# Ten one-hot lookups instead of eight, and a new order of the later stages, in a recommendation tower

### Which function is being tuned?

```python
e = jnp.stack([tbl_0[ids[:, 0]], ..., tbl_25[ids[:, 25]]], axis=1)      # (512, 26, 128), float32
sd = jnp.einsum('bfd,bd->bf', e, dense)
ss = jnp.einsum('bfd,bgd->bfg', e, e)
pairs = ss[:, iu, ju]                                                  # 325 pairs, i < j
h = jnp.concatenate([dense, sd, pairs, dense], axis=1)                 # 607 columns
h = jnp.maximum(h @ W_top1 + b_top1, 0.0)                              # 512
h = jnp.maximum(h @ W_top2 + b_top2, 0.0)                              # 256
y = h @ W_top3
```

### What does the change do?

`LOOKUP` gets fields 22 and 23, so ten fields are looked up by one-hot products and 16 are gathered. Since the number of groups follows from that, a chunk's gathers now go in four groups of four instead of five of three and four. The model's costs in `schedule` are new, and the list of the later sections too: the Gram of chunk 2 comes ahead of chunk 0's second layer, that of chunk 3 ahead of chunk 1's, and each Gram from chunk 1 on needs all turns of its own chunk.

```diff
-LOOKUP = [3, 4, 7, 8, 11, 19, 20, 21]
+LOOKUP = [3, 4, 7, 8, 11, 19, 20, 21, 22, 23]
...
-    cost = {"lookup": 3.5, "gram": 0.8, "pairs": 0.3, "dense1": 0.9, "layer1": 2.6, "layer2": 0.9, "layer3": 0.4}
+    cost = {"lookup": 5.4, "gram": 1.9, "pairs": 0.4, "dense1": 0.9, "layer1": 2.7, "layer2": 0.9, "layer3": 0.5}
...
-    order, clock, done = [], 7.0, 0
+    order, clock, done = [], 9.0, 0
 
     def ready(n):
-        return 5.0 + 1.04 * (n // GROUPS * NG + GROUP_AT[n % GROUPS + 1])
+        return 5.0 + 1.27 * (n // GROUPS * NG + GROUP_AT[n % GROUPS + 1])
...
     main += grams(0, 0, PARTS) + grams(1, 0, PARTS // 2) + [("dense1", 0), ("pairs", 0)] + grams(1, PARTS // 2, PARTS)
-    main += [("layer1", 0), ("pairs", 1), *layer2(0), ("dense1", 1), ("layer3", 0), ("layer1", 1)]
-
-    main += grams(2, 0, PARTS)
-    main += [*layer2(1), ("dense1", 2), ("pairs", 2), ("layer3", 1), ("layer1", 2), ("dense1", 3)]
-    main += grams(3, 0, PARTS)
-    main += [*layer2(2), ("pairs", 3), ("layer3", 2), ("layer1", 3), *layer2(3), ("layer3", 3)]
-    needed = {("gram", 1, 0): 2 * GROUPS}
-    needed |= {("layer1", 1): 3 * GROUPS, ("dense1", 3): 4 * GROUPS}
+    main += [("layer1", 0), ("pairs", 1)] + grams(2, 0, PARTS) + [*layer2(0), ("dense1", 1), ("layer3", 0), ("layer1", 1)]
+    main += [("pairs", 2)] + grams(3, 0, PARTS) + [*layer2(1), ("dense1", 2), ("layer3", 1), ("layer1", 2)]
+    main += [("dense1", 3), *layer2(2), ("pairs", 3), ("layer3", 2), ("layer1", 3), *layer2(3), ("layer3", 3)]
+    needed = {("gram", c, 0): (c + 1) * GROUPS for c in range(1, CHUNKS)}
```

### What does the profiler show before the change?

The page is one execution under the profiler, slowest core; times in us unless marked ns, Lnnn a source line. Parts: engine busy times, 40 slices in busy tenths (PEclk is TensorE's granted clock), DMA queues, the critical chain, the costliest instruction groups (busy, mean ns, idle before and its releaser), DMA issues.

```text
span 117.5 us, 3367 instructions
## 1 busy us (share of the span) xinstructions
PE 92.3 (78%) x1460; PEld 74.1 (63%) x1460; DVE 70.3 (60%) x104; ACT 52.9 (45%) x80; POOL 73.2 (62%) x76
## 2 busy tenths in 40 slices
PE   5918996971999696878950799879975899939992
PEld 2305874641778575666740799677965789839890
DVE  5239999909998999896309203926221964118222
ACT  4049859549689879944420030211510415400311
POOL 1777687777777778677767767777777771000000
PEclk9996899999589999999999559999999999985999
DMA  3799999998999999312212112112112111000000
GB/s 70 187 238 244 224 223 227 209 221 192 238 224 255 222 254 249 111 45 59 59 50 60 56 52 64 47 50 63 49 50 71 46 49 46 6 0 6 0 0 1
DMA packets 7318, 13.27 MB, mean 113 GB/s; under 512 B 2368, under 2 KB 3520, under 8 KB 7304
## 3 DMA queue, kind: packets, MB, share of 16 engines
q1 hardware_dynamic: 5000, 8.34, 31.9%
q0 software_dynamic: 2304, 4.72, 15.4%
HBM read 13.05 MB, written 0.00 MB: 111 GB/s over the span
## 4 chain that ended last, share of the span: by engine, by line
PE 37%; DMA 26%; DVE 21%; issue 8%; SPq 3%; ACT 2%; DVEq 0%
DMA want<-ids_lookup 26%; PE gram L353 12%; PE wide L386 7%; DVE hot L555 7%; PE ring L405 6%; DVE flipped L591 5%; DVE low L542 4%; PE ring L315 3%; PE wide L376 2%; PE ring L362 2%; PE wide L332 2%; PE wide L333 2%; DVE gram_rows L577 2%; DVE featT L626 2%; SPq L257 1%
## 5 line engine op out<-in xcount | busy, mean ns | idle before, releaser
L287 POOL DMA_INDIRECT rows<-tbl,idx x72 | 73.0, 1015 | 24.0 <-issue 21.4
L332 PE MATMUL wide<-hot,high 125*128 125x512 f32 x64 | 27.8, 435 | 9.6 <-DVE low L542 6.5
L555 DVE TENSOR_TENSOR hot<-want,rowid 125x512 fp32r<-125x512 int32 x48 | 30.6, 694 | 4.9 <-DMA want<-ids_lookup 4.9
L333 PE MATMUL wide<-hot,low 125*128 125x512 f32 x64 | 26.9, 421 | 0.0
L332 PEld LDWEIGHTS wide<-hot,high 125*128 125x128 f32 x64 | 13.0, 204 | 15.6 <-issue 11.6
L353 PE MATMUL gram<-featT 128*32 128x26 f32 x1024 | 13.6, 202 | 9.4 <-issue 4.9
L353 PEld LDWEIGHTS gram<-featT 128*32 128x32 f32 x1024 | 11.8, 118 | 11.7 <-issue 7.4
L577 DVE COPY gram_rows<-gram 128x416 f32<-128x416 f32 x4 | 2.4, 592 | 21.6 <-PE gram L353 21.6
L333 PEld LDWEIGHTS wide<-hot,low 125*128 125x128 f32 x64 | 13.2, 206 | 2.4
L450 ACT ACTIVATE high<-table 125x1024 fp32r<-125x1024 f32 (+1 forms) x9 | 8.6, 962 | 9.2 <-DMA table<-tbl 8.3
L626 DVE COPY featT<-ring 128x384 f32<-128x384 f32 (+1 forms) x11 | 10.3, 941 | 3.2 <-PE ring L315 3.2
(11 more groups left out here) (32 smaller groups left out, 55.5 us busy)
## 6 DMA issues: line engine op xcount, KB each, us to landing
table<-tbl SPq DMA_DIRECT2D x8, 448.0 KB
want<-ids_lookup SPq DMA_DIRECT2D x8, 256.0 KB, 7.5
rows<-tbl,idx POOLq DMA_INDIRECT x72, 6.8
wp<-w_pairs SPq DMA_DIRECT2D x3, 234.0 KB
w2s<-w SPq DMA_DIRECT2D x2, 256.0 KB, 8.8
wd<-w_dense SPq DMA_DIRECT2D x2, 256.0 KB, 8.7
table<-tbl SPq DMA_DIRECT2D x8, 52.0 KB
dense_rows<-dense SPq DMA_DIRECT2D x1, 256.0 KB, 8.8
```

Source lines behind the costliest of these rows:

```text
L287: pool.indirect_dma_start(rows[:, c % ROWBUFS, f, :], None, tables[GATHER[f]], bass.IndirectOffsetOnAxis(ap=idx[:, c, f:f + 1], axis=0),). ...
L332: nc.tensor.matmul(wide[q % 2][:], high[0:RP, q % 2, k, :], mov, start=(k == 0), stop=False)
L333: nc.tensor.matmul(wide[q % 2][:], low[0:RP, q % 2, k, :], mov, start=False, stop=(k == KL - 1)).then_inc(hot_used, 1)
L555: nc.vector.tensor_tensor(hot[0:RP, n % HOT, :], want[0:RP, q, :], rowid[0:RP, k:k + 1].to_broadcast([RP, B]), ALU.is_equal).then_inc(hot_ ...
```

### How long did it take before?

| | before |
|---|---|
| measured times, us | 118.49, 119.41, 121.29 |
| the profiled execution: time, span, us | 119.38, 117.5 |
| mean granted TensorE clock | 0.927 |
| busy: TensorE, VectorE, ScalarE, GpSimd, us | 92.3, 70.3, 52.9, 73.2 |
| moved by DMA | 13.27 MB, 7,318 packets |
| last lookup copied into `featT`, first Gram product | 55.7 us, 56.0 us |

### What was expected?

It took VectorE with the table loads to bound the lookup half, and TensorE's work and idle time the second: 66.6 + 44.2 + 8 = 118.8 us of span, about 120.5 us of time, range 116.5 to 124.

### Faster or slower?

Change in run time: +9.2%.

The kernel after takes 129.65 us (129.18 to 130.92) against 120.1 us before (the median of four; a fourth run of 120.79 us has come to the three of the table): 1.0916 times as long, interval 1.076 to 1.107. It is 9 per cent slower, where 120.5 us had been forecast.

A forecast was written before the change was run, and what follows sets the result against it.

The forecast's parts named there:

- 55.7 + 10.9 = 66.6 us: End of the lookup half: two more lookups, paced by VectorE with the table loads, put the first Gram product at 66.6 us.
- The price of the pair: In the lookup half: two more lookups cost 10.9 us, wholly on the path.
- a gain of 4.4 us: Second half: 27 fewer gathered blocks to transpose there, 16 instead of 43, make 4.4 us less TensorE work.
- the wait at 3 us: Chunk 3's first group, ahead of the second Gram: 52nd gather at 72.5 us, wanted at about 71; some 3 us new waiting.
- The strongest way to slower: Second half: TensorE, its queue in order, stands before each of chunk 3's four groups; idle stays 11 us, giving 123.5 us.
- 52.2 us forecast: Second half, from the first Gram on: 44.2 us of TensorE work plus 8 us idle, against 61.8 us before.
- The waits around the flip: Second half: a whole Gram or dense layer before the pairs needing each flip hides the 1.8 us transposes and stands around them.
- its estimate of 8 us idle: Second half: TensorE's idle time put at 8 us instead of 13.2, an estimate.
- 44.2: Second half: TensorE's work after the change, in us, against 48.6 before, with 4.4 us less transposing.

### Why was the prediction wrong?

**The main cause.** TensorE takes its work in one fixed order, and the new order puts all turns of chunk 2 (the transposes of its gathered fields) ahead of the first Gram. The last of them needs the 48th gather, which lands at 70.6 us at GpSimd's pace, whatever the lookups do (the turn began at 69.8 to 70.7 us in all four kernels traced with it in that place); so the first Gram, which needs none of chunk 2, starts at 71.5 us instead of 56.0. Moving just the three last turns of chunk 2 ahead of the first Gram, in a kernel with ten lookups and the old order, took it from 120.1-121.0 us to 128.6 us, and its first Gram from 62.9 to 71.3 us. The other way round, putting every turn of the new order behind its gather took the kernel after from 129.65 to 124.04 us, and its first Gram to 63.3 us. The turns stand there because the model in `schedule` takes them to be ready: its line `5.0 + 1.27 * ...` gives 66.0 us for the 48th gather and 20.2 us for the 12th, whose turns could start at 70.7 and 25.5 us.

**The first half was forecast by the wrong limit.** The prediction put the first Gram at 55.7 + 10.9 = 66.6 us, by VectorE's pace in the lookups. The price of the pair was right: with and without the two extra lookups, in the same order, the last lookup ends 10.5 us apart. The lookups' last product in the kernel after, at 67.3 us, also lies near 66.6, but that is luck: the first eight lookups can run 3.7 us faster than in the profile before, and a stand of 5.0 us, which the prediction did not have, gave that back. What failed is the step that took the end of the lookups for the start of the Gram. The prediction said of chunk 2's turns that they "come during the longer lookup stage" and booked that as a gain of 4.4 us. Its own arithmetic shows that the last of them doesn't: gathers 1.25 us apart with the 72nd issued by 97.5 us put the 48th at 97.5 - 24 x 1.25 = 67.5 us, ahead of its landing, and later than 66.6. It saw TensorE, whose queue is in order, wait for a gather that isn't there yet only at the 52nd, one group too late, and so priced the wait at 3 us behind the first Gram instead of in front of everything. Of the 9.4 us that the span missed by (128.2 against 118.8), 4.9 lie in this half and 4.5 in the second.

**The strongest way to slower was the right mechanism at the wrong place.** It named TensorE standing at turns paced by gathers, but at chunk 3's four groups, at 123.5 us. In the kernel after TensorE stands at none of chunk 3's turns; it stands 5.0 us at chunk 0's third group and 3.0 us at chunk 2's last.

**The early stand of 5.0 us costs nothing by itself.** It delays the lookups, whose last products end at 67.3 us. With this stand alone taken away (one turn behind each lookup, chunk 2's still ahead of the first Gram) they ended at 63.4 us, but the first Gram stayed at 70.9 and the time at 129.4 us: the time was spent waiting for the 48th gather instead.

**The second half: 52.2 us forecast, 56.7 measured.** The waits around the flip, VectorE's turning and folding of a Gram, went down as forecast: TensorE's idle time other than the stalls inside the Grams fell from 8.0 us (12.9 - 4.9) to 3.1 us (10.8 - 7.7). But these stalls, for which the profile shows no wait, grew. From the waits of TensorE, from the first Gram on, first the kernel before and then after (us in total, times, longest):

```profile
PE gram L353 <- issue: 4.9, 3, 2.0
```

```profile
PE gram L349 <- issue: 7.7, 5, 2.4
```

The prediction had no price for that row, so its estimate of 8 us idle was short by 2.8. The work was also 45.9 us instead of 44.2. The second layers are 1.3 us of that (10.8 us against 9.5 before): two of the four ran at a granted clock of 0.50, shortly behind a stall, where one had done so before. The sum itself was also rounded down: 118.8 us and the 1.9 us by which the time lay above the span before make 120.7, not 120.5.

**What the rest of the change is worth.** Two fields fewer to gather, in four groups instead of five, won 5.4 us (114.67 against 120.07 us, with the two lookups left out); the two lookups gave 5.9 us of it back. So ten lookups in the old order took 120.1 and 121.0 us, the time before, which is about what the prediction said for the whole change. The new list of Grams and layers, with turns behind their gathers, still took 124.0 us, 3 to 4 us more than the old list. From the first Gram on its stalls inside the Grams take 7.8 against 5.7 us, and TensorE's work 45.3 against 43.6 us, at a granted clock of 0.94 against 0.97. Whether the list makes these longer, or only happens to put the stalls at worse places, is not settled; the turns of the two are not at the same places either. Also open is why the first eight lookups ran 3.7 us faster with 16 gathered fields, where no stand lay among them, than in the profile before (split of the eighth table at 45.5 against 49.2 us). At the fourth table the two are already 3.2 us apart (24.3 against 27.5): there VectorE waited 2.81 us, before, for indices that took 10.1 us to land, where none took more than 6.9 with ten fields in the old order. Why they took so long is not shown.

### What carries over to other kernels?

Where one engine's work is a fixed list, go through the list item by item and set beside each the time at which its input lands, as a trace shows it and not a formula (66.0 against 70.6 us here); an item that comes ahead of its input stops all that stands behind it, and a later item that needs none of it pays. A shorter wait ahead of such an item brings nothing, as the kernel with its early stand taken away shows (129.4 against 129.65 us). When two streams are traded against each other, here gathers against lookups, price each by leaving it out in the same order: 5.4 and 5.9 us.

### What did the runs show of the hardware?

Many small matmuls in a row stall without a wait that the profile shows. The stalls inside the Grams last 0.9 to 2.4 us, but for one of 0.23, and without that one lie, in the kernels before and after, 127, 380, 381, 381 or 632 matmuls apart, near multiples of 127; 64 extra matmuls at the start moved them by 64. 127 matmuls with their weight loads are 254 instructions. The Trainium skill, page "Runtime: NRT & Kernel Launch", section "Instruction fetch mechanics", says that an engine's instructions are brought in blocks of 256 and that crossing a boundary is mostly hidden. The spacing agrees; if the stalls are this loading, it is not hidden here, where the rows show up to 2.43 us at one of them inside the Grams, whose 128 matmuls and weight loads pass in 1.8 us. The transfers speak for it. Late in each trace, when the gathers are through, the only traffic until the output is single transfers of 16 KB, the size of an instruction packet by the page of the kernel after (11 packets, 0.18 MB). In the kernel after some of them begin at 91.2, 102.0 and 105.4 us, and TensorE goes on from its stalls at 93.57, 104.46 and 108.19 us, 2.4, 2.5 and 2.8 us later. In all nine traces each of the 18 stalls in this part, 0.23 to 2.43 us long, ends 2.2 to 2.8 us behind the start of such a transfer; other such transfers have no stall behind them. No run took the loading away, so it was not shown to be the cause.

A stand can be paid twice. The busy times by stretch of the kernel after: a stall of chunk 3's Gram, then chunk 1's second layer behind it, then a later stretch (columns: PE, PEld, DVE, ACT and POOL, with the granted clock third from the end):

```profile
105.80:108.10 2.30, 0.00 (x0) 0.00 (x0) 0.00 (x0) 0.00 (x0) 0.00 (x0) 1.00 0.00 0
109.00:111.80 2.80, 2.80 (x16) 2.80 (x14) 2.43 (x4) 0.19 (x1) 0.00 (x0) 0.50 0.00 0
113.00:116.00 3.00, 3.00 (x27) 2.75 (x26) 0.00 (x0) 1.01 (x3) 0.00 (x0) 1.00 0.02 5
```

After a stall of 2.43 us the granted clock is 0.50, the 1.2 GHz level, through the second layer, and back at 1.00, 2.4 GHz, in the next stretch. The second layer takes 3.56 us there against 1.79 us where the clock was full (chunk 2's, at 117.76 us of the chain). The stand of 2.96 us before the first Gram was followed by 0.50 too, from 71 to 74 us. Not every stand is: behind one of 1.71 us in the kernel before (up to 89.39 us) and one of 2.11 us in the kernel with ten fields in the old order (up to 105.17 us) the granted clock stayed at 1.00. The Trainium skill, page "TensorE: Matmul & The Clock Gate", section "Part 1: The HAM clock gate (the "warmup" mystery)", gives these two levels for a busy and an idle array; the rows agree on the levels.
